# Transfers, weight maxima and weight loads rearranged in a linear-attention and mixture-of-experts layer

**Profiler page.** One profiled execution on the slowest core, in us unless ns is written; L12 is line 12 of the kernel. 1 busy time (PEld: TensorE's weight loads), 2 busy tenths in 40 slices (PEclk: granted clock), 3 DMA queues, 4 the chain that ended last, 5 costly groups with the idle time before them and its releaser, 6 DMA issues.

```text
span 934.7 us, 24453 instructions
## 1 busy us (share of the span) xinstructions
PE 797.9 (85%) x8205; PEld 561.2 (60%) x8205; DVE 553.9 (59%) x1193; ACT 422.4 (45%) x811; POOL 393.9 (42%) x454
## 2 busy tenths in 40 slices
PE   3778777979767889468999999999999999988882
PEld 3567666767656677345666666666666666654441
DVE  3676766976857887557943334334333343368675
ACT  2554444665345565233444444444444444444442
POOL 3122221655265756568269995000000000357773
PEclk8898988999979999779999999999999999998987
DMA  6342322445413454169311111111111212245554
GB/s 225 95 104 68 87 77 68 141 129 156 125 47 100 143 141 133 69 233 394 100 36 57 58 63 58 58 60 61 58 58 57 64 58 63 85 122 168 173 165 129
DMA packets 72598, 100.15 MB, mean 107 GB/s; under 512 B 8224, under 2 KB 61472, under 8 KB 70432
## 3 DMA queue, kind: packets, MB, share of 16 engines
q1 hardware_dynamic: 58448, 69.76, 25.9%
q0 software_dynamic: 6528, 17.83, 5.8%
q10 hardware_dynamic: 7504, 11.01, 3.3%
HBM read 66.86 MB, written 31.72 MB: 105 GB/s over the span
## 4 chain that ended last, share of the span: by engine, by line
PE 40%; issue 5%; POOL 5%; DVE 3%; DMA 3%; ACTq 2%; ACT 1%; POOLq 0%; DVEq 0%
PE bank L1188 23%; PE bank L1198 11%; PE bank L1179 4%; POOL ya L1456 3%; DMA ya<-ys_scratch,gi 2%; PE bank L1173 2%; ACTq L296 2%; POOL rsc L1462 1%; DVE cmb L1346 1%; DVE cmb L1352 1%; POOL xs_scratch L524 0%; DVE stc L1357 0%; DVE mvc L1363 0%; PE bank L725 0%; DMA ys_scratch<-yo 0%
## 5 line engine op out<-in xcount | busy, mean ns | idle before, releaser
L1188 PE MATMUL bank<-W,xh 128*128 (+1 forms) x832 | 254.2, 388 | 15.7 <-DVE xl L1393 15.5
L1386 DVE TENSOR_TENSOR gl<-bank,gh 128x512 f16<-128x512 f32 x104 | 71.7, 690 | 169.0 <-ACT gh L1237 168.9
L1188 PE MATMUL bank<-W,xl 128*128 (+1 forms) x416 | 160.4, 385 | 0.0
L1198 PE MATMUL bank<-W,gh 128*128 (+1 forms) x832 | 141.9, 273 | 0.2 <-DVE gl L1386 0.2
L1188 PEld LDWEIGHTS bank<-W,xh 128*128 128x128 f16 x832 | 81.6, 100 | 77.0 <-DVE xl L1393 20.4
L1198 PE MATMUL bank<-W,gl 128*128 (+1 forms) x416 | 113.4, 273 | 0.0
L1404 DVE SCALAR_TENSOR_TENSOR gg<-sl,w_scale,bank 128x512 f32<-128x512 f32 x104 | 77.6, 746 | 54.6 <-PE bank L1188 49.5
L1450 POOL COPY gi<-pos_all 128x4 uint32 (+1 forms) x16 | 2.9, 178 | 232.8 <-DMA ys_scratch<-yo 232.8
L817 DVE TENSOR_TENSOR_SCAN W<-W,diag 128x1024 f32<-128x1024 f32 x32 | 71.6, 2278 | 49.4 <-DMA W<-gate_scratch 49.4
L1198 PEld LDWEIGHTS bank<-W,gh 128*128 128x128 f16 x832 | 81.3, 98 | 31.8 <-issue 0.7
L584 PE MATMUL bank<-xnT,wT 128*128 128x256 f32 x384 | 95.2, 400 | 0.7 <-ACT xnT L366 0.7
(11 more groups left out here) (177 smaller groups left out, 1354.0 us busy)
## 6 DMA issues: line engine op xcount, KB each, us to landing
W<-gate_scratch SPq DMA_DIRECT2D x32, 512.0 KB, 6.9
xt<-xs_scratch SPq DMA_DIRECT2D x104, 128.0 KB, 2.1
W<-in_L_ffn_ew_dram ACTq DMA_DIRECT2D x21, 512.0 KB, 11.3
ys_scratch<-yo SPq DMA_DIRECT2D x72, 128.0 KB, 1.7
x_in<-in_L_attn_x_dram SPq DMA_DIRECT2D x16, 256.0 KB, 3.0
x_res<-in_L_attn_x_dram SPq DMA_DIRECT2D x16, 256.0 KB, 3.9
x_scratch<-x SPq DMA_DIRECT2D x16, 256.0 KB, 7.5
xs_scratch<-xn SPq DMA_DIRECT2D x16, 256.0 KB, 8.1
```

The costliest lines, as they stand in the source:

```text
L1188: last = mm(dst[t.side][:, :], a[t.side][:, k, :], W16[:, e, m, s, k * H:(k + 1) * H], start=(n == 0), stop=(n == 3 * KC - 1))
L1198: last = mm(pYB[t.side][:, 0:D], a[t.side][:, c, :], W16[:, e, 2, s, c * D:(c + 1) * D], start=(n == 0), stop=(n == 3 * HC - 1))
L1386: V.tensor_tensor(gl[u.side][:, :, :].rearrange("p c t -> p (c t)"), pGT[:, :], gh[u.side][:, :, :].rearrange("p c t -> p (c t)"), ALU.sub ...
```

**Timings so far.**

| what | value |
|---|---|
| median of the runs | 941.64 us |
| the profiled execution: its own time, its span | 936.45 us, 934.7 us |
| mean granted TensorE clock | 0.941 |
| PE busy | 797.9 us (85%) |
| DVE busy | 553.9 us (59%) |
| ACT busy | 422.4 us (45%) |
| POOL busy | 393.9 us (42%) |
| bytes moved | 100.15 MB, mean 107 GB/s |

**Task.**

```
x = x + layernorm(attention(layernorm(x)))
x = x + layernorm(ffn(layernorm(x)))
```

**Change tried.**

1. `x_in` gets 5 buffers in place of 3, the second load of x is gone, and the residual reads `x_in`.
2. SP's list is reordered: the gates are stored and spread first; x is loaded only when `k_feature` (i-1) is done; x1 and xn2 are stored only when `scan` (i-1) is done.
3. The spread is four transfers of 256 KB, two for w = 0 and then two for w = 1, each w with a semaphore of its own; each scan waits only for its w.
4. The maxima go through memory (`share_largest`, on SP's queue): a store of [128, n], a wait, a load of it repeated over the partitions, and a reduction on DVE at the start of `scales`. Both `partition_all_reduce` are gone. In phase A the pieces are taken three each in i = 1 and 2, behind `k_feature` and ahead of `scan`; the exchange is at i = 3, `scales` at i = 4, and expert 0 is prepared at i = 5 to 8. In phase B the exchange is in SP's body 11 and `scales` in body 12.
5. Of the late experts, 2 and 3 are loaded by SP at i = 17, behind the last use of their place; 4 to 8 by ACT, two matrices per body in bodies 0 to 7.

```diff
-        XIN = 3
+        XIN = 5
-        x_res = [sa(f"x_res{n}", [P, B, D]) for n in range(2)]
+        spread_a = wtmp_b[0][:, 0:HEAD * P].rearrange("p (q e) -> p q e", q=P)
+        g_loaded = [[sem(f"g_loaded{n}_{w}") for w in range(2)] for n in range(2)]
...
+        def share_largest(eng, spread, first, end):
+
+            late = int(first > 0)
+            eng.wait_ge(s_wmax, 1 + late * (end - first))
+            eng.dma_start(largest_d[late][:, :], wmax[:, 0, first:end]).then_inc(s_wlargest, 16)
+            eng.wait_ge(s_wlargest, 16 * (1 + late))
+            eng.dma_start(spread[:, :, :].rearrange("p q e -> p (q e)"),
+                          largest_d[late].rearrange("q e -> (q e)").unsqueeze(0).broadcast_to([P, P * (end - first)]))               .then_inc(s_wall, 16)
...
             def load_x(s):
-                need(sp, S["xn_ready"], B * (s - XIN + 1))
+                need(sp, S["x1_ready"], s - XIN + 1)
                 sp.dma_start(x_in[s % XIN][:, :, :], x_by_step[s]).then_inc(x_loaded[s % XIN], 16)
-
-            def load_residual(s):
-                need(sp, S["x1_ready"], s - 1)
-                sp.dma_start(x_res[s % 2][:, :, :], x_by_step[s]).then_inc(xr_loaded[s % 2], 16)
...
             def spread_gates(s):
                 need_dma(sp, g_stored, s)
-                need(sp, S["decay_ready"], 2 * (s - 1))
-                for u in range(NU):
-                    sp.dma_start(gbc[s % 2][u * TS:(u + 1) * TS, :, :].rearrange("p w n -> p (w n)"),
-                                 gates_d[s % 2, u].rearrange("h n -> (h n)").unsqueeze(0)
-                                 .broadcast_to([TS, GH * A * TS])).then_inc(g_loaded[s % 2], 16)
+                for w in range(2):
+                    need(sp, S["decay_ready"], 2 * (s - 2) + w + 1)
+                    for u in range(NU):
+                        sp.dma_start(gbc[s % 2][u * TS:(u + 1) * TS, w, :],
+                                     gates_d[s % 2, u, w * 4:(w + 1) * 4].rearrange("h n -> (h n)").unsqueeze(0)
+                                     .broadcast_to([TS, 4 * A * TS])).then_inc(g_loaded[s % 2][w], 16)
...
             for i in range(FIRST, LAST):
                 on(store_gates, i - 1)
+                on(spread_gates, i - 1)
+                if i + 2 < C:
+                    need(sp, S["kT_ready"], i)
                 on(load_x, i + 2)
                 if -1 <= i < HEAD - 1:
                     load_experts(sp, i + 1, i + 2)
-                on(load_residual, i - 1)
-                on(spread_gates, i - 1)
+                if i == HEAD + 1:
+                    share_largest(sp, spread_a, 0, HEAD)
+                if 3 <= i < C + 3:
+                    need(sp, S["decay_ready"], 2 * min(i, C))
                 on(store_x1, i - 3)
                 on(store_xn2, i - 4)
+                if i == C + 1:
+                    sp.wait_ge(S["PV_done"], C * B)
+                    sp.wait_ge(S["state_ready"], C * NU)
+                    load_experts(sp, HEAD, HEAD + AHEAD)
...
-                if i == PARTS + 1:
-                    pool.wait_ge(s_wmax, 1)
-                    pool.partition_all_reduce(wmax[:, 1, 0:HEAD], wmax[:, 0, 0:HEAD], P, RMAX).then_inc(s_wall, 1)
...
+            link(V.tensor_reduce(wmax[:, 1, at], spread[:, :, :].rearrange("p q e -> p e q"), AX_X, ALU.max))
...
-                need_dma(dve, g_loaded, s, NU)
                 need(dve, S["kd_ready"], 2 * s)
                 need(dve, S["probs_ready"], 2 * B * s)
                 for w in range(2):
+                    need_dma(dve, [g_loaded[n][w] for n in range(2)], s, NU)
...
+                if t.index == SHARE:
+                    share_largest(sp, spread_b, HEAD, NE)
...
-                if 0 <= t.index < NE - HEAD:
-                    load_experts(act, HEAD + t.index, HEAD + t.index + 1)
+                for j in (2 * t.index, 2 * t.index + 1):
+                    if 0 <= j < 3 * (NE - HEAD - AHEAD):
+                        load_matrix(act, HEAD + AHEAD + j // 3, j % 3)
...
-            pool.wait_ge(s_wmax, 1 + NE - HEAD)
-            pool.partition_all_reduce(wmax[:, 1, HEAD:NE], wmax[:, 0, HEAD:NE], P, RMAX).then_inc(s_wall, 1)
```

More of the change, by code:

```diff
@@ L217, in sandwich_kernel @@
         tot = sa("tot", [P, 2, E])
+        largest_d = [nc.dram_tensor(f"largest_scratch{n}", [P, m], F32).ap() for n, m in enumerate((HEAD, NE - HEAD))]
         gates_d = nc.dram_tensor("gate_scratch", [2, NU, GH, A * TS], F32).ap()
@@ L232, in sandwich_kernel @@
         x_loaded = [sem(f"x_loaded{n}") for n in range(XIN)]
-        xr_loaded = [sem(f"xr_loaded{n}") for n in range(2)]
         x1_stored = [sem(f"x1_stored{n}") for n in range(2)]
@@ L237, in sandwich_kernel @@
         g_stored = [sem(f"g_stored{n}") for n in range(2)]
-        g_loaded = [sem(f"g_loaded{n}") for n in range(2)]
+        g_loaded = [[sem(f"g_loaded{n}_{w}") for w in range(2)] for n in range(2)]
         s_total = sem("s_total")
@@ L312, in store_gates @@
                 need(sp, S["gz_ready"], 2 * (s + 1))
-                need_dma(sp, g_loaded, s - 2, NU)
+                for w in range(2):
+                    need_dma(sp, [g_loaded[n][w] for n in range(2)], s - 2, NU)
                 sp.dma_start(gates_d[s % 2].rearrange("u h n -> h u n"),
@@ L445, in scalar_a @@
                 on(q_feature, i - 1)
-                if 0 <= i - PARTS - 3 < 3:
-                    high(i - PARTS - 3)
+                if 0 <= i - SPLIT - 1 < 3:
+                    high(i - SPLIT - 1)
                 on(k_feature, i - 1)
@@ L748, in tensor_a, with scales @@
             mm(X2[:, 0:E], ones[:, :], before[:, :, NB], start=True, stop=True).then_inc(s_total, 1)
-        def scales(link, dve, first, end):
+        def scales(link, dve, spread, first, end):
             V = nc.vector
-            dve.wait_ge(s_wall, 1 + int(first > 0))
+            dve.wait_ge(s_wall, 16 * (1 + int(first > 0)))
             at = slice(first, end)
+            link(V.tensor_reduce(wmax[:, 1, at], spread[:, :, :].rearrange("p q e -> p e q"), AX_X, ALU.max))
             link(V.tensor_scalar(wmax[:, 0, at], wmax[:, 1, at], 1e-30, None, ALU.max))
@@ L953, in link, with largest @@
                 dve.wait_ge(dve_chain, n[0])
[L955 to L960, removed]
+            def largest(e):
+                dve.wait_ge(s_w[e], 16 * 3)
+                for m in range(3):
+                    V.tensor_reduce(wpart[:, e, m:m + 1], W[:, e, m, :], AX_X, ALU.max,
+                                    apply_absolute_value=True).then_inc(s_wpart, 1)
             def largest_of_parts():
@@ L978, in prepare @@
             def prepare(i):
[L979 to L985, removed]
+                if i == SPLIT:
+                    scales(link, dve, spread_a, 0, HEAD)
                     dve.wait_ge(s_scale, 1)
-                m = i - PARTS - 3
+                m = i - SPLIT - 1
                 if 1 <= m <= 3:
@@ L1007, in vector_a @@
                 on(k_feature, i - 1)
+                if 1 <= i <= HEAD:
+                    largest(i - 1)
+                if i == HEAD:
+                    largest_of_parts()
                 on(scan, i - 1)
@@ L1336, in vector_b @@
             beside += [lambda e=e: largest_of(e) for e in range(HEAD, NE)]
-            beside += [lambda: scales(link, dve, HEAD, NE)]
-            assert len(beside) <= EARLY
+            beside += [lambda: None, lambda: scales(link, dve, spread_b, HEAD, NE)]
+            assert len(beside) == SHARE + 2
             def mix(c, t):
```

18 lines of the change are left out of this document (11 added, 7 removed).

**After the run.** Faster: a run takes 6.0% less time than it did.

The changed kernel takes 881.4 us (median of 10 runs, 877.1 to 885.6), the one before 939.2 us on the same chips (930.5 to 947.6): a ratio of 0.940, 95% interval 0.936 to 0.944, 57.8 us less. The forecast was 889 with a range of 866 to 914. Two more executions of the changed kernel stand outside these ten, one of 873.9 us and the profiled one of 888.2 us, which is a slow one. It is 6.8 us above the median, so the two traces differ by 48.2 us only.

The account below looks back on a forecast made before the run. Phase A was held bound by DVE's loop waiting for the gates, phase B by PE except at its start; 48.6 + 0 + 4 = 52.6 us off 936.45 gives 883.8, as a median 889, range 866 to 914.

Parts of the forecast that it names:

- The loop of DVE and the gates: Phase A: storing, spreading and scanning the gates sets the 20.0 us period; DVE's wait falls from 49 to under 12 us.
- When the gates are back: Phase A, after the gates' store: w = 0 lands at 5.3 us, w = 1 at 7.6, where all landed at 9.9.
- The pace of 18.3 us: Phase A: each of fourteen periods takes 18.3 us, 1.0 above PE's 17.3 us of work.
- PE's stops: PE's idle time for issue in attend, phase A: half of 27.1 us stays, 13.5 us.
- The halves: Phase A's spread split by w: the first scan need not wait for the second half, worth 2.3 us per step.
- the rival that undid them: Smaller transfers are through no sooner, so periods are 19.3 us: 14 us more, 903 us; chance 0.10.
- x ahead of the spread: Phase A, SP's queue: the 512 KB of x ahead of the spread delay it 2.3 us per step.
- The holds on SP's queue: Phase A: SP's waits ahead of x, x1 and xn2 cost nothing, hidden by the period.
- The rival with a stop of 6.3 us in every step: Phase A: late stores and x stall PE in each of 15 steps, ending slower at 970 us; chance 0.04.
- The reduce: Removing partition_all_reduce: 11.7 us off one 31.7 us step in phase A, zero in phase B.
- The 2 us for the weight pieces: Phase A: moved weight maxima, exchange and new reduction set at +2 us against the plain steps.
- Phase B's start: First bodies of phase B: ACT no longer stands behind its own loads, 4 us saved, bounds 0 and 8.

Follow-up runs that it names:

- the two other traces with the same phase A: Two edits of the changed kernel: all late weights on ACT's queue (881.7 us), and partition_all_reduce back in phase B alone (877.2 us).
- the experiment: The changed kernel with all late weights on ACT's queue again, three matrices per body in bodies 0 to 6: 881.7 us, ratio 0.947.

**Why the prediction was right, and where it was not.**

*The loop of DVE and the gates* was the bound, and it went: 8.3 us of wait are left, under the 12 that were to show it. The step from 224.3 has none, and PE is the bound in it. Phase A gave 45.5 us in the trace, and 48.8 and 58.1 us in the two other traces with the same phase A, where 48.6 were forecast.

*When the gates are back.* The forecast was t0 + 5.3 for w = 0 and t0 + 7.6 for w = 1. The landings in the trace are 6.8 and 9.3 us behind the store in the median step, and 10.1 in the kernel before: the whole spread is through 0.8 us sooner, not 2.3. DVE's wait is small all the same: it comes in eight steps, 1 us in the mean, and in the others DVE is not ready before the data.

*The pace of 18.3 us.* Leaving out the first, the periods without a stop over 1 us are 16.8 to 18.5 us, and 19.6 and 20.3 in two steps with routing work on DVE and PE; those with one are 20.0 to 23.4, but for the one from 40.8 (18.5 us, a stop of 2.4 at the projection of v). The text said that the steps from 200 on would be 17.5 to 19: the one from 202.7 is 21.6 us with a stop of 2.8, the one from 224.3 is 19.6. The mean of the fourteen is 19.65 us, and 18.3 with 15.5 us of extras over fourteen is 19.4.

*PE's stops: the size was right by luck.* I halved them because the spread would be through 2.3 us sooner with nothing queued behind it. The kernel with the two transfers first in the list has that in part (its scans start 1.0 us sooner than before in the median step, and nothing is queued with the spread) and keeps 27.2 us. What the runs show in its place is that a stop lasts until PE's instruction load gets its turn, and that this comes at the end of a transfer: the longest stop in `attend` is 4.9 us with two transfers, 3.9 with four of long rows, 1.8 to 3.2 in the traces with four of short rows, 1.4 with eight and 1.3 with almost no bytes. The changed kernel's 14.3 us lie near the forecast of 13.5, but the same phase A had 8.2 us in another execution. That a load gets in where a transfer ends is plain in the two-transfer trace (15 of 16); in the changed kernel the ends lie so close together that the records can't tell.

*The halves* were taken as worth 2.3 us of DVE's wait, of which PE would take most; the rival that undid them was priced at 14 us. They are worth 28: 16 by more and shorter transfers (13 of it at equal rows) and 11 by the earlier start of the first scan. This is the term that was mis-sized. The sum did not suffer, because half of the stops had been taken off it for another reason.

*x ahead of the spread* was counted with 2.3 us in each step. Putting it back costs 5.7 us in the median, not clear of the scatter. The first scan starts at 8.2 us behind the store in the median step of that trace, 0.5 later than in the changed kernel and not 2.3.

*The holds on SP's queue* were put at nothing, and nothing shows (880.8). The rival with a stop of 6.3 us in every step did not come: the changed kernel has 8 stops in `attend`, none over 3.1 us.

*The reduce* was in the sum with 11.7 us, and undoing it costs 12; in phase B it was put at zero, and no cost shows. The 2 us for the weight pieces were not measured by themselves.

*Phase B's start*: 4 forecast, 4.6 in the trace (22.6 to 18.0), of which 3.5 come from the two streams by the trace of the experiment. *Between the phases*: zero forecast, 0.7 gained.

The Trainium skill's advice to use transfers of 1 MiB or more and not to bother with two transfers to disjoint halves of the partitions ("DMA: Bandwidth & Descriptors", rules for kernel authors) does not lead to the best time here: with the same bytes, and both scans waiting for all of them, two transfers take 909 us and four 893 to 896.

The prediction took the skill's rule that an engine goes round its queues packet by packet (same page, queues, rings and completion order) to mean that a load passes after one row, and found that rows 6 does not agree. The rule speaks of packets of typically 9 to 17 descriptors. The two-transfer trace has 128 rows of 8 KB, which over 16 engines and two transfers is four rows each. If these four are one packet, the rule lets a load in at the end of a transfer, and the trace agrees with it. No run shows where a packet ends.

**What to carry to other kernels.**

Where an engine with thousands of small instructions idles for "issue" beside a large transfer, cut the transfer into pieces before moving it: the stops get shorter even where the data are not wanted sooner. When a transfer round trip stands in the loop that sets the pace, let the first consumer wait only for its own part. The all-reduce over partitions on POOL cost this pipelined loop a dozen us, and nothing that shows where POOL was off the path, so ask which of the two it is before replacing it. And do not compare two kernels by the sum of such stops in one trace each: the same phase A gave 8.2 and 15.3 us.

**What the hardware showed that was not expected.**

PE's instruction loads get their turn where a transfer of another queue ends, so PE's longest stop belongs to how the 1 MB is cut: 4.9 us with 2 x 512 KB, 1.4 us with 8 x 128 KB. PE goes on 1.5 us behind the end of the packet of 16 KB in the stop that was followed. The `partition_all_reduce` is 0.4 us of work with 5.9 us of idle POOL ahead and 7.6 us behind. And executions of one kernel differ by 14 us (873.9 to 888.2 us for the changed kernel, the profiled one included) and 17 us (930.5 to 947.6 us for the kernel before). For the changed phase A the traces show the scatter as stops of PE; why a load comes early in one execution and late in another is open.
